# Merging input normalisation, feed-forward network and state-space dynamics of a two-layer recurrent kernel into one stage

## The chip, the cores and the metric

The kernel runs on one core of a Trainium2 chip. The metric is the device time of one execution in microseconds (us), the median of several runs. The engines are TensorE (matmuls; PE, and PEld for its weight loads), VectorE (DVE), ScalarE (ACT), GpSimd (POOL) and SyncE (SP), which here only issues transfers.

## The reference

The input has 4 sequences (batches) of 512 tokens with 256 features. The first layer normalises it and feeds two branches: a Mamba2 block (64 heads of 64, state of 128, convolution over 4 tokens) and a gated feed-forward network whose result gates it. The second layer is attention with routed experts. What the change touches computes, in the reference's terms:

```python
xn = (x - mean) / sqrt(var + 1e-5)                  # layernorm
# feed-forward branch, 1024 inner features
gate0 = silu((silu(xn @ Wg) * (xn @ Wu)) @ Wd)
# dynamics: part of the Mamba2 block, B, C: 128 features, dt: 64 heads
B, C = silu(conv4(xn @ W_B)), silu(conv4(xn @ W_C))
dt = softplus(xn @ W_dt + dt_bias)
cum = cumsum(dt * -exp(A_log))                       # within a chunk
# kept for later: exp(cum), exp(cum[last]), exp(cum[last] - cum),
# and the products of B and C below the diagonal
```

## The kernel before

Tokens lie in 16 tiles of 128; a batch is 4 tiles. Matrix products are made with split operands: each fp32 operand is a high part (a copy on ScalarE) and a low part (the difference, on VectorE), and `split_matmuls` (L47) issues three matmuls for each: high x high, high x low, low x high. Lines L54, L55 and L56 are these three, for every stage.

The program is a row of stages. Each has its own semaphores, a list of instructions for each engine, and a barrier at its end, so nothing of one stage overlaps the next. An engine works its list strictly in order, and waits stand in it. The stages concerned are:

- `constants_phase` (L1174): GpSimd writes an identity and a causal mask.
- `layernorm_phase` (L60), tag `ln`: SyncE loads x in four parts of four tiles. VectorE makes statistics of all 16 tiles, then mean, variance and scales for all at once. Even tiles are normalised on VectorE, odd ones on ScalarE. TensorE transposes them, a pair of tiles (a group g) at a time, and the copies give `xt_hi` and `xt_lo`.
- `gated_ffn_phase` (L161), tag `ffn`: for each batch 8 steps m of 128 inner features. A step is `hidden` (12 matmuls of 512 columns into banks `pg` and `pu`), SiLU (ScalarE, L339), the gated product (VectorE, L391), the high part (ScalarE, L342), the low part (VectorE, L399), and `down` (12 matmuls of 256 columns, accumulating in `po`). `down` of step m follows `hidden` of step m+1; the last of a batch follows its own. At a batch's end ScalarE applies SiLU to `po` and stores it (L355, L333). Weights are loaded in 12 pieces through three raw buffers and split, six pieces ahead of the first step. Batch 0 is written out, batches 1 to 3 are a hardware loop.
- `dynamics_phase` (L420), tag `dyn`: 12 projections (four batches, three blocks of weights) of six matmuls each, convolution by one ScalarE operation and three dependent VectorE taps of `y` (L569, L603), SiLU, B turned and multiplied with C (L526, L530), then the softplus of dt, written out from exp and log (L578 to L636, reciprocal at L631), the scan (L642), exponentials, two fields of tables turned by TensorE (L539), and stores. GpSimd clears the accumulators `out_acc` and `sq_acc` meanwhile, and ScalarE's queue sends `blank`, zeros for a 12.7 MB buffer that a much later stage uses.
- `ssm_phase` (L701) is the state-space part, the largest stage. It begins by reading the stored tables and splitting its first weights. Its code is in pipelines with given lags.

Of the kernel before, what the change touches and what calls it, by code (L numbers as in the profile page):

```python
# [12 lines left out]
P = 128  # L13
# [147 lines left out]
def gated_ffn_phase(nc, tag, mt, wg_dram, wu_dram, wd_dram, xt_hi, xt_lo, gate_out, router=None, residual=None):  # L161

    with ExitStack() as ctx:
        sb = lambda n, s, d=F32: ctx.enter_context(nc.sbuf_tensor(f"{tag}_{n}", s, d))
        sem = ctx.enter_context(phase_semaphores(nc, tag))
        CH = 512  # L170
        TILES = CH // P
        w_hi = sb("w_hi", [P, 2 * KT, mt * P], F32R)
        w_lo = sb("w_lo", [P, 2 * KT, mt * P], F32R)
        wd_hi = sb("wd_hi", [P, mt, DM], F32R)
        wd_lo = sb("wd_lo", [P, mt, DM], F32R)
        RAW = 3
        w_raw = sb("w_raw", [P, RAW, CH])
        h = sb("h", [P, 2, SEQ])
        h_hi = sb("h_hi", [P, 2, SEQ], F32R)
        h_lo = sb("h_lo", [P, 2, SEQ], F32R)  # L180
        og = sb("og", [P, CPB, DM])
        wb = sb("wb", [P, 2, SEQ]) if router else None
        res = sb("res", [P, CPB, DM]) if residual else None
        pg = ctx.enter_context(nc.psum_tensor(f"{tag}_pg", [P, 2, SEQ], F32))
        pu = ctx.enter_context(nc.psum_tensor(f"{tag}_pu", [P, 2, SEQ], F32))
        po = ctx.enter_context(nc.psum_tensor(f"{tag}_po", [P, CPB, 512], F32))
        raw_in = [sem(f"raw_in{i}") for i in range(RAW)]
        w_hi_done, w_lo_done = sem("w_hi_done"), sem("w_lo_done")
        gate_ready, up_ready = sem("gate_ready"), sem("up_ready")
        silu_done = sem("silu_done")  # L190
        up_used = sem("up_used")

        h_ready = sem("h_ready") if router else up_used
        h_hi_done = sem("h_hi_done")
        h_lo_done = sem("h_lo_done")
        down_done = sem("down_done")
        out_used = sem("out_used")
        out_stored = sem("out_stored")
        wb_in = [sem(f"wb_in{i}") for i in range(2)] if router else None
        s_in, x_in, scaled, added = (sem(n) for n in ("s_in", "x_in", "scaled", "added"))  # L200
        block = ctx.enter_context(nc.Block())


        loads = []
        for c in range(mt // TILES):
            cols = slice(c * CH, (c + 1) * CH)
            for s in range(2):
                for k in range(KT):
                    i = s * KT + k
                    loads.append(((wg_dram, wu_dram)[s][k * P:(k + 1) * P, cols], w_hi[:, i, cols], w_lo[:, i, cols]))  # L210
            for m in range(c * TILES, (c + 1) * TILES, CH // DM):
                ms = slice(m, m + CH // DM)
                loads.append((wd_dram.rearrange("(m p) d -> p m d", p=P)[:, ms, :],
                              wd_hi[:, ms, :].rearrange("p m d -> p (m d)"), wd_lo[:, ms, :].rearrange("p m d -> p (m d)")))
        PER = len(loads) * TILES // mt
        batch_of = lambda dram, b: (dram.rearrange("(b t p) d -> b p t d", b=BATCH, p=P)[bass.ds(b, 1)]
                                    .rearrange("b p t d -> (b p) t d"))

        def due(m):
# [25 lines left out]
        def _(sp):  # L245
            def load(n):
                if n >= RAW:
                    sp.wait_ge(w_lo_done, n - RAW + 1)
# [173 lines left out]

# [1756 lines left out]
```

## Time and profile before

| | us |
|---|---|
| Median of 3 runs | 1921.79 (1921.68 to 1921.8) |
| Profiled execution | 1924.18 |
| Its span, first to last instruction | 1922.5 |
| TensorE busy | 1655.3 (86%) |
| VectorE busy | 1375.1 (72%) |
| ScalarE busy | 1408.9 (73%) |
| GpSimd busy | 932.2 (48%) |
| Mean granted TensorE clock | 0.940 |

In a table by stretch, the columns are the stretch, its length, the busy time and number of instructions of PE, PEld, DVE, ACT and POOL, the granted TensorE clock (1.00 is 2.4 GHz, 0.50 is 1.2 GHz), the share in which the DMA engines were busy, and GB/s. In a timeline a row has start, duration, engine, line, operation, output and inputs, shape and count; brackets hold the idle time before it and what ended it. "SPq" and "ACTq" are transfers as issued by that engine. Timeline rows of matmuls overlap, since matmuls are pipelined: the distance between starts is the time that one takes.

### The profile page before, as it was taken

Reading aid. Unit: us, or ns where it says so; the run is one execution under the profiler, and the core shown is the slowest. Engines: PE = TensorE matmul, PEld = TensorE weight load, DVE = VectorE, ACT = ScalarE, POOL = GpSimd, SP = SyncE. Lnnn points to the kernel's source line nnn. Section 1 sums busy time; section 2 is a strip of 40 time slices with the busy share of each in tenths; the row PEclk is TensorE's granted clock in tenths of the full one; section 3 lists DMA queues with packets and bytes.
Section 4 is the critical chain, followed back from the end, with each engine's and each line's share of the span. In section 5 each row is a group of like instructions: output and inputs, shape, how many; then the busy total and the mean of one; then the engine's idle time right before and its main releaser. Section 6 shows DMA issues by size and latency. Waiting matters only on the chain. (4 is left out here: it accounts for less than half of the span.)

```text
span 1922.5 us, 41124 instructions
## 1 busy us (share of the span) xinstructions
PE 1655.3 (86%) x11558; PEld 1388.8 (72%) x11559; DVE 1375.1 (72%) x3085; ACT 1408.9 (73%) x2650; POOL 932.2 (48%) x933
## 2 busy tenths in 40 slices
PE   4997459999999999999999999973289999869990
PEld 3886348888888888888888888862166666648880
DVE  5333849889988899889988898855656867643445
ACT  4333449999999999999999999952166868646761
POOL 0001006777777777777777777770113223235662
PEclk9998779999999999999999999995689999989995
DMA  3002941111111111111111111114133332439736
GB/s 108 14 20 64 233 121 46 35 40 45 47 43 37 41 45 45 34 39 45 45 36 41 45 45 34 30 35 153 31 59 82 89 75 73 96 111 323 247 115 219
DMA packets 155547, 148.33 MB, mean 77 GB/s; under 512 B 53175, under 2 KB 137918, under 8 KB 155330
## 3 DMA queue, kind: packets, MB, share of 16 engines
q1 hardware_dynamic: 123042, 101.34, 20.3%
q10 hardware_dynamic: 24016, 26.67, 5.0%
q0 software_dynamic: 8400, 19.29, 2.8%
q8 instruction: 36, 0.59, 0.1%
q14 instruction: 53, 0.43, 0.1%
HBM read 90.79 MB, written 47.91 MB: 72 GB/s over the span
## 5 line engine op out<-in xcount | busy, mean ns | idle before, releaser
L985 DVE SCALAR_TENSOR_TENSOR ssm_y<-ssm_px,ssm_prm,ssm_y 128x511 f32<-128x511 f32 (+2 forms) x384 | 286.5, 746 | 14.9 <-ACT ssm_y L906 5.9
L1091 POOL TENSOR_TENSOR ssm_h_lo<-ssm_t,ssm_h_hi 128x512 fp32r<-128x512 f32 x128 | 165.8, 1295 | 96.4 <-ACT ssm_h_hi L952 96.4
L1079 POOL TENSOR_TENSOR ssm_t<-ssm_t 128x384 f32<-128x384 f32 x128 | 129.7, 1013 | 131.1 <-DVE ssm_t L1039 131.0
L1003 DVE SCALAR_TENSOR_TENSOR ssm_m_t<-ssm_pd,cb_m 128x512 f32<-128x512 f32 x256 | 175.2, 684 | 12.3 <-ACT ssm_pd L926 11.3
L1575 ACT ACTIVATE at_pe_<-at_sc,at_nm 128x128 f32<-128x128 f32 (+3 forms) x256 | 136.3, 547 | 49.3 <-DVE at_nm L1657 45.5
L926 ACT ACT_TABLE_LOAD x128 | 164.2, 1283 | 2.3
L1097 POOL TENSOR_TENSOR sq_acc<-sq_acc,ssm_sq 128x512 f32<-128x512 f32 x128 | 165.7, 1295 | 0.1
L913 ACT ACT_TABLE_LOAD x127 | 162.9, 1283 | 2.2
L1085 POOL TENSOR_TENSOR ssm_t<-ssm_t,ssm_sg 128x512 f32<-128x512 f32 x128 | 164.3, 1284 | 0.1
L926 ACT ACTIVATE ssm_pd<-ssm_pd 128x512 f32<-128x512 f32 x256 | 149.0, 582 | 8.2 <-PE ssm_pd L828 2.8
L1651 DVE TENSOR_REDUCE at_mx<-at_sc 128x1 f32<-128x128 f32 (+3 forms) x256 | 124.5, 486 | 37.4 <-PE at_sc L1460 35.6
L1070 POOL TENSOR_TENSOR ssm_xw<-ssm_xdt,ssm_tab 128x384 f32<-128x384 f32 x128 | 106.5, 832 | 86.1 <-DVE ssm_xdt L994 86.1
L54 PE MATMUL ssm_po<-ssm_wo_hi,ssm_h_hi 128*128 128x256 f32 x512 | 142.9, 279 | 3.6 <-POOL ssm_h_lo L1091 3.6
L55 PE MATMUL ssm_po<-ssm_wo_lo,ssm_h_hi 128*128 128x256 f32 x512 | 142.6, 278 | 0.0
L56 PE MATMUL ssm_po<-ssm_wo_hi,ssm_h_lo 128*128 128x256 f32 x512 | 142.5, 278 | 0.0
L852 PE MATMUL ssm_pyd<-ssm_m_t,ssm_xdt 128*64 128x128 f32 x2048 | 140.1, 279 | 0.0
L1039 DVE TENSOR_TENSOR ssm_t<-ssm_ps,ssm_er 128x384 f32<-128x384 f32 x128 | 71.3, 557 | 93.6 <-PE ssm_ps L871 93.5
L54 PE MATMUL ssm_px<-xt_hi,ssm_w_hi 128*128 128x512 f32 x256 | 115.1, 450 | 21.6 <-DVE ssm_w_lo L968 15.8
L1029 DVE SCALAR_TENSOR_TENSOR ssm_S<-ssm_S,ssm_tab,ssm_ps 128x64 f32<-128x64 f32 x512 | 119.7, 275 | 7.0 <-ACT ssm_S L938 2.5
L2102 POOL DMA_INDIRECT planes<-moe_y,moe_oid x95 | 92.8, 977 | 62.1 <-issue 30.1
L852 PEld LDWEIGHTS ssm_pyd<-ssm_m_t,ssm_xdt 128*64 128x64 f32 x2048 | 109.2, 136 | 17.2 <-issue 0.7
L1471 PE MATMUL at_tp<-ident,at_pe_ 128*128 128x128 f32 x640 | 114.3, 278 | 4.3 <-ACT at_pt_ L1584 1.1
(335 smaller groups left out, 5122.0 us busy)
## 6 DMA issues: line engine op xcount, KB each, us to landing
ssm_er<-ecum SPq DMA_DIRECT2D x256, 96.0 KB, 2.8
sorted<-blank ACTq DMA_DIRECT2D x1, 12730.0 KB
moe_xr<-sorted SPq DMA_DIRECT2D x23, 536.0 KB
at_stack<-at_split SPq DMA_DIRECT2D x192, 64.0 KB
ssm_w_raw<-in_w_xg SPq DMA_DIRECT2D x16, 512.0 KB, 3.7
moe_pl<-planes SPq DMA_DIRECT2D x32, 256.0 KB, 5.0
ssm_wo_raw<-in_w_out SPq DMA_DIRECT2D x16, 257.0 KB, 3.2
moe_w<-in_f_gate ACTq DMA_DIRECT2D x8, 384.0 KB, 6.0
```

What stands on the lines that cost most here:

```text
L54: pe.matmul(out, w_hi[k], x_hi[k], start=(k == 0 and not seeded), stop=False, skip_group_check=part)
L55: pe.matmul(out, w_hi[k], x_lo[k], start=False, stop=False, skip_group_check=part)
L56: last = pe.matmul(out, w_lo[k], x_hi[k], start=False, stop=(k == n - 1 and not more), skip_group_check=part)
L852: last = pe.matmul(pyd[e * HD:(e + 1) * HD, t], xdt[:, j % R, c * P + e * HD:c * P + (e + 1) * HD], m_t[:, j % R, e, t], start=True, stop= ...
L913: act.activation(sg[:, j, :], pg[:, :], ACT.Silu).then_inc(gate_done, 1)
L926: act.activation(pd[:, :], pd[:, :], ACT.Exp, scale=(1.0, -1.0)[e]).then_inc(exp_done, 1)
L985: dve.scalar_tensor_tensor(y[:, j % 2, i:SEQ], px[:, 0:SEQ - i], prm[:, j, 3 - i:4 - i], y[:, j % 2, i:SEQ], ALU.mult, ALU.add).then_inc(t ...
L1003: dve.scalar_tensor_tensor(m_t[:, j % R, e, :], pd[:, :], 1.0, cb_m[:, c:c + CPB, :].rearrange("p c i -> p (c i)"), ALU.min, ALU.mult)\
L1085: pool.tensor_tensor(h[:, j % R, :], t2[:, j % R, :], sg[:, j, :], ALU.mult).then_inc(h_ready, 1)
L1091: pool.tensor_tensor(h_lo[:, j % 2, :], h[:, j % R, :], h_hi[:, j % 2, :].bitcast(F32), ALU.subtract)\
L1097: pool.tensor_tensor(sq_acc[:, j // 2, :], sq_acc[:, j // 2, :], sq[:, j % 2, :], ALU.add).then_inc(acc_done, 1)
L1575: act.activation(pe_[:, u % 4, 0:n], sc[u % 4][:, 0:n], ACT.Exp, bias=nm[:, i, h:h + 1], accum_out=rs[:, i, h:h + 1]).then_inc(exp_done, 1)
```

## The change

The four stages `constants`, `ln`, `ffn` and `dyn` become one, `front_phase`. It has 32 feed-forward steps n (four batches of 8), all written out, without a loop. `down` of step n-2 follows `hidden` of step n, and the hidden buffers are three instead of two. Only the four tiles of batch 0 are normalised before step 0, and the statistics of the other 12 tiles follow step 0 on VectorE; their normalisation and transposes are in steps 1 to 4 (`TURN_AT`). Weight pieces, 14 with the dynamics' two, are loaded through four raw buffers, four pieces ahead of the first step.

The dynamics are laid between the steps: dt's projections in steps 7 and 8, B and C of the four batches in steps 9, 13, 18 and 23 with taps and SiLU in the two steps that follow, softplus from step 9 to 15 (one or two operations a step, between the gated product and the low part on VectorE), exponentials in 16 and 17, the turned fields in 17 and 21. Two banks, `side`, serve all of this. The softplus buffers lie over x once it is normalised. The clearing of `out_acc` and `sq_acc` moves to the start of the state-space stage on GpSimd. The blank transfer is issued at the end of step 9.

The old phases' removal isn't shown. `statistics`, `scales`, `even_tile`, `high`, `low` and `split_low` do what their namesakes did.

```diff
+def front_phase(nc, x_dram, wg_dram, wu_dram, wd_dram, w_bcdt, conv_bc, dt_prm, ident, causal, xt_hi, xt_lo, b_tok, c_t, cb_m,
+                gate_out, scratch, early, blank, sorted_d):
...
+    MT = INTER // P
+    STEPS, LAG, R = BATCH * MT, 2, 3
+    CH, TILES, RAW, W = 512, 4, 4, 3 * P
...
+        over = x[:, :, :].rearrange("p (i t) d -> p i (t d)", i=4)
+        cum, u, z, av = (over[:, i, :] for i in range(4))
+        last, last_b = sb("last", [P, NT // 2]), dt_t[:, :].rearrange("p (h c) -> p h c", h=HEADS)
...
+        SPLIT_AT = {0: (4, 5), 1: (6, 7), 2: (8, 9), 3: (10,), 4: (11,), 5: (12,), 6: (13,)}
+        TURN_AT = {2: (2, 3), 3: (4, 5), 4: (6, 7)}
+        DT_AT = {7: (0, 1), 8: (2, 3)}
+        CONV_AT = {9: 0, 13: 1, 18: 2, 23: 3}
+        FIELD_AT = {17: 0, 21: 1}
...
+            load_x(0)
+            for n in range(2 * KT):
+                load_weights(n)
+            for b in range(1, BATCH):
+                load_x(b)
...
+            sp.wait_ge(last_out, 32)
+            sp.wait_ge(tr, 2)
+            sp.dma_start(dt_t[:, :],
+                         last_d.rearrange("(a h) c -> a (h c)", a=1).broadcast_to([P, HEADS * NT])).then_inc(last_in, 16)
...
+            sp.wait_ge(ev, 3 * BATCH)
+            sp.dma_start(tab_d, tab[:, :, :, :, :, :].rearrange("p k b f c e -> p (k b f c e)")).then_inc(out_c, 16)
+            sp.wait_ge(out_c, 112)
+            sp.wait_ge(out_stored, 16 * BATCH)
...
+            def turn(g):
+                pe.wait_ge(xn_even, g + 1)
+                pe.wait_ge(xn_odd, g + 1)
+                wait(pe, lo_done, g - 1)
...
+            def project_dt(b):
+                if b == 0:
+                    pe.wait_ge(w_lo_done, DYN + KT)
+                    pe.wait_ge(lo_done, NT // 2)
+                wait(pe, v_ready, b - 1)
+                project(side[b % 2], b, 2, proj_dt)
+
+            def project_bc(b):
+                for s in range(2):
+                    pe.wait_ge(v_ready, BATCH)
+                    if b < 2:
+                        wait(pe, cbe, 2 * (b - 1) + s + 1 if b else 0)
+                    else:
+                        pe.wait_ge(ev, 4 * (b - 2) + 2 * s + 2)
+                    project(side[s], b, s, proj)
...
+            def turn_b(b):
+                pe.wait_ge(bc_ready, 2 * b + 2)
+                pe.wait_ge(taps, 3 * (2 * b + 2))
...
+            def turn_field(f):
+                src, ready = ((dt_t, vec["dt"]), (v, scal["wst"]))[f]
+                pe.wait_ge(ready, 1)
+                for q in range(2):
+                    pe.wait_ge(cbe, 2 * (f + 1) + q + 1)
...
+            pe.wait_ge(const, 4)
+            turn(0)
+            turn(1)
+            for n in range(STEPS + LAG):
+                if n < STEPS:
+                    hidden(n)
+                if n >= LAG:
+                    down(n - LAG)
+                for g in TURN_AT.get(n, ()):
+                    turn(g)
+                for b in DT_AT.get(n, ()):
+                    project_dt(b)
+                if n in CONV_AT:
+                    project_bc(CONV_AT[n])
+                if n - 2 in CONV_AT:
+                    turn_b(CONV_AT[n - 2])
+                if n in FIELD_AT:
+                    turn_field(FIELD_AT[n])
...
+            def silu(n):
+                act.wait_ge(gate_ready, n + 1)
+                wait(act, h_lo_done, n - R + 1)
...
+            def evacuate(b):
+                act.wait_ge(down_done, MT * (b + 1))
+                wait(act, out_stored, 16 * b)
+                act.activation(og[:, :], po[:, :], ACT.Silu).then_inc(out_used, 1)
+                act.wait_ge(out_used, b + 1)
...
+            def conv_silu(b, s):
+                act.wait_ge(taps, 3 * (2 * b + s + 1))
+                if s == 0:
+                    wait(act, cbd, 2 * b)
...
+            def rates():
+                act.activation(a_neg[:, :], dp[:, 1:2], ACT.Exp).then_inc(scal["rate"], 1)
+                act.wait_ge(v_ready, BATCH)
+                act.wait_ge(xn_even, NT // 2)
+                act.wait_ge(turned, NT // 2)
+                act.activation(av, v[:, :], ACT.Abs).then_inc(scal["abs"], 1)
+                act.wait_ge(scal["abs"], 1)
+                act.activation(av, av, ACT.Exp, scale=-1.0).then_inc(scal["exp"], 1)
...
+            deviation(0, slice(0, CPB))
+            split_high(0)
+            odd_tile(0)
+            odd_tile(1)
+            split_high(1)
+            high(0)
+            split_high(2)
+            high(1)
+            split_high(3)
+            for n in range(STEPS):
+                silu(n)
+                if n == 1:
+                    deviation(1, slice(CPB, NT))
+                for i in SPLIT_AT.get(n, ()):
+                    split_high(i)
+                for g in TURN_AT.get(n + 1, ()):
+                    odd_tile(g)
+                if n - 1 in CONV_AT:
+                    conv_silu(CONV_AT[n - 1], 0)
+                if n - 2 in CONV_AT:
+                    conv_silu(CONV_AT[n - 2], 1)
+                if n == 9:
+                    rates()
+                if n == 10:
+                    logarithm()
+                if n == 16:
+                    decays()
+                if n == 17:
+                    state_weights()
+                hidden_high(n)
+                b, m = divmod(n - LAG, MT)
+                if b >= 0 and m == MT - 1:
+                    evacuate(b)
+                for g in TURN_AT.get(n, ()):
+                    high(g)
+                for b in DT_AT.get(n, ()):
+                    take_dt(b)
+                if n in CONV_AT:
+                    conv_first(CONV_AT[n], 0)
+                    conv_first(CONV_AT[n], 1)
+                if n == 9:
+                    act.wait_ge(blank_set, 1)
+                    act.dma_start(sorted_d.rearrange("(p n) c -> p n c", p=P),
+                                  blank[:, :].unsqueeze(1).broadcast_to([P, BLOCKS, ROW])).then_inc(early, 16)
+            evacuate(BATCH - 1)
...
+            def conv_taps(b, s):
+                dve.wait_ge(conv0, 2 * b + s + 1)
+                for j in range(1, 4):
...
+            def softplus(n):
...
+                elif n == 13:
+                    dve.wait_ge(vec["den"], 1)
+                    dve.reciprocal(u, u).then_inc(vec["rec"], 1)
+                    dve.wait_ge(vec["num"], 1)
+                    dve.tensor_tensor(z, z, av, ALU.mult).then_inc(vec["num2"], 1)
+                elif n == 14:
+                    dve.wait_ge(vec["num2"], 1)
+                    dve.wait_ge(vec["rec"], 1)
+                    dve.tensor_tensor(z, z, u, ALU.mult).then_inc(vec["q"], 1)
+                    dve.wait_ge(vec["q"], 1)
+                    dve.scalar_tensor_tensor(dt_t[:, :], v[:, :], 0.0, z, ALU.max, ALU.add).then_inc(vec["dt"], 1)
+                elif n == 15:
+                    dve.wait_ge(vec["dt"], 1)
+                    dve.wait_ge(vec["rate"], 1)
+                    dve.tensor_scalar(v[:, :], dt_t[:, :], a_neg[:, :], None, ALU.mult).then_inc(vec["da"], 1)
+                    dve.wait_ge(vec["da"], 1)
+                    dve.wait_ge(keep_done, 2)
+                    dve.tensor_tensor_scan(cum, keep[:, :], v[:, :], 0.0, ALU.mult, ALU.add).then_inc(vec["cum"], 1)
...
+            statistics(0, 0, 1)
+            scales(0, 0, 1)
+            even_tile(0)
+            even_tile(1)
+            split_low(0)
+            low(0)
+            split_low(1)
+            low(1)
+            split_low(2)
+            split_low(3)
+            for n in range(STEPS):
+                gated(n)
+                if n == 1:
+                    scales(1, 1, BATCH)
+                for i in SPLIT_AT.get(n, ()):
+                    split_low(i)
+                for g in TURN_AT.get(n + 1, ()):
+                    even_tile(g)
+                softplus(n)
+                if n - 1 in CONV_AT:
+                    conv_taps(CONV_AT[n - 1], 1)
+                if n == 24:
+                    take_last()
+                hidden_low(n)
+                if n == 0:
+                    statistics(1, 1, BATCH)
+                for g in TURN_AT.get(n, ()):
+                    low(g)
+                if n in CONV_AT:
+                    conv_taps(CONV_AT[n], 0)
+                if n - 2 in CONV_AT:
+                    take_b(CONV_AT[n - 2])
+                    take_cb(CONV_AT[n - 2])
+                if n in FIELD_AT:
+                    take_field(FIELD_AT[n])
...
+                if isinstance(k, int) and k == 0 and j == 1:
+                    dve.wait_ge(zeroed, 2)
...
+            pool.memset(out_acc[:, :, :], 0.0).then_inc(zeroed, 1)
+            pool.memset(sq_acc[:, :, :], 0.0).then_inc(zeroed, 1)
+            pool.wait_ge(zeroed, 2)
...
-        constants_phase(nc, ident, causal)
-        layernorm_phase(nc, "ln0", x, ident, xt_hi, xt_lo)
-        gated_ffn_phase(nc, "ffn", INTER // P, f0_gate, f0_up, f0_down, xt_hi, xt_lo, gate0)
         with ExitStack() as mamba:
+            early = mamba.enter_context(phase_semaphores(nc, "mamba"))("early")
+            blank = sb(mamba, "blank", [P, ROW])
+            b_tok, c_t, cb_m = sb(mamba, "b_tok", [P, NT, NS]), sb(mamba, "c_t", [P, T]), sb(mamba, "cb_m", [P, NT, P])
+            front_phase(nc, x, f0_gate, f0_up, f0_down, w_bcdt, conv_bc, dt_prm, ident, causal, xt_hi, xt_lo, b_tok, c_t, cb_m,
+                        gate0, scratch, early, blank, sorted_d)
             out_acc, sq_acc = sb(mamba, "out_acc", [P, NT, DM]), sb(mamba, "sq_acc", [P, BATCH, SEQ])
-            with ExitStack() as ssm:
-                early = ssm.enter_context(phase_semaphores(nc, "mamba"))("early")
-                blank = sb(ssm, "blank", [P, ROW])
-                b_tok, c_t, cb_m = sb(ssm, "b_tok", [P, NT, NS]), sb(ssm, "c_t", [P, T]), sb(ssm, "cb_m", [P, NT, P])
-                dynamics_phase(nc, xt_hi, xt_lo, w_bcdt, conv_bc, dt_prm, ident, causal, b_tok, c_t, cb_m, scratch,
-                               out_acc, sq_acc, early, blank, sorted_d)
-                ssm_phase(nc, xt_hi, xt_lo, w_xg, w_out, prm, ident, b_tok, c_t, cb_m, scratch, out_acc, sq_acc, early)
+            ssm_phase(nc, xt_hi, xt_lo, w_xg, w_out, prm, ident, b_tok, c_t, cb_m, scratch, out_acc, sq_acc, early)
             x1_sb = sb(mamba, "x1_sb", [P, NT, DM])
             mamba_output_phase(nc, x, gate0, out_acc, sq_acc, x1_sb, x1)
             layernorm_phase(nc, "ln1", None, ident, xt_hi, xt_lo, x=x1_sb, xn_dram=xn1)
```

## Rows read from the trace of the kernel before

**Rows 1.** F.
```profile
PE 1655.3 (86%) x11558; PEld 1388.8 (72%) x11559; DVE 1375.1 (72%) x3085; ACT 1408.9 (73%) x2650; POOL 932.2 (48%) x933
```

**Rows 2.** T.
```profile
33.80:175.20 141.40, 137.69 (x768) 119.73 (x768) 50.47 (x74) 48.36 (x77) 0.00 (x0) 1.00 0.08 28
175.20:259.40 84.20, 29.75 (x136) 22.89 (x136) 50.81 (x70) 29.54 (x37) 9.46 (x10) 0.70 0.83 219
```

**Rows 3.** L.
```profile
PE dyn_pt L539 <- DVE dyn_dt_t L636: 17.0, 1, 17.0
```

**Rows 4.** T.
```profile
2.65 2.10 SPq L89 DMA_DIRECT2D ln_x<-in_x  x4
...
6.63 5.83 DVE L103 BATCH_NORM_STATS2 ln_stats<-ln_x 128x6 f32<-128x256 f32 x16 [6.63 <-DMA ln_x<-in_x]
12.50 1.17 DVE L106 BATCH_NORM_AGGREGATE ln_mv<-ln_stats 128x2 f32<-128x6 f32 x16
...
15.40 1.94 PE L136 MATMUL ln_pt<-ident,ln_xn 128*128 128x128 f32 x8 [15.40 <-DVE ln_xn L121]
16.52 0.60 ACT L155 ACTIVATE xt_hi<-ln_pt 128x512 fp32r<-128x512 f32 x1 [0.78 <-PE ln_pt L136]
...
33.84 0.79 PE L54 MATMUL ffn_pg<-xt_hi,ffn_w_hi 128*128 128x512 f32 x1 [7.84 <-DVE ffn_w_lo L374]
```

**Rows 5.** T.
```profile
165.70 0.60 ACT L339 ACTIVATE ffn_h<-ffn_pg 128x512 f32<-128x512 f32 x1 [1.37 <-PE ffn_pg L56]
...
169.88 0.60 ACT L339 ACTIVATE ffn_h<-ffn_pg 128x512 f32<-128x512 f32 x1 [1.37 <-PE ffn_pg L56]
...
174.87 0.28 PE L56 MATMUL ffn_po<-ffn_wd_hi,ffn_h_lo 128*128 128x256 f32 x1
...
180.33 0.37 SPq L475 DMA_DIRECT2D dyn_w_raw<-in_w_bcdt  x1
...
253.42 0.38 SPq L765 DMA_DIRECT2D ssm_w_raw<-in_w_xg  x1
...
259.46 0.79 PE L54 MATMUL ssm_px<-xt_hi,ssm_w_hi 128*128 128x512 f32 x1 [15.76 <-DVE ssm_w_lo L968]
```

**Rows 6.** T.
```profile
189.22 0.39 PE L54 MATMUL dyn_pp<-xt_hi,dyn_w_hi 128*128 128x512 f32 x1
...
190.62 0.40 PE L54 MATMUL dyn_pp<-xt_hi,dyn_w_hi 128*128 128x512 f32 x1
...
208.78 0.60 PE L526 MATMUL dyn_pt<-ident,dyn_b_t 128*128 128x128 f32 x4
...
210.11 0.60 PE L526 MATMUL dyn_pt<-ident,dyn_b_t 128*128 128x128 f32 x4
```

**Rows 7.** G.
```profile
L391 DVE TENSOR_TENSOR ffn_h<-ffn_pu,ffn_h 128x512 f32<-128x512 f32 x32 | 22.1, 691 | 64.4 <-PE ffn_pu L56 58.5 <-ACT ffn_h L339 5.9
...
L603 DVE SCALAR_TENSOR_TENSOR dyn_y<-dyn_pp,dyn_cp,dyn_y 128x511 f32<-128x511 f32 x8 | 6.0, 745 | 7.7 <-ACT dyn_y L569 7.7
```

**Rows 8.** T.
```profile
213.49 1.28 ACT L580 ACT_TABLE_LOAD   x1
...
222.72 6.55 DVE L631 RECIPROCAL dyn_u<-dyn_u 128x1024 f32<-128x1024 f32 x1
...
233.69 2.29 DVE L642 TENSOR_TENSOR_SCAN dyn_cum<-dyn_keep,dyn_v 128x1024 f32<-128x1024 f32 x1
```

**Rows 9.** T.
```profile
267.00:270.00 3.00, 1.73 (x8) 1.06 (x6) 1.75 (x3) 1.99 (x4) 0.00 (x0) 1.00 0.29 51
270.00:273.00 3.00, 2.45 (x7) 1.92 (x8) 0.49 (x1) 1.18 (x1) 0.00 (x0) 0.67 0.00 0
```

**Rows 10.** T.
```profile
181.65 3.51 POOL L504 MEMSET out_acc<- 128x4096 f32 x1
...
184.01 0.60 ACTq L555 DMA_DIRECT2D sorted<-blank  x1
...
278.93 0.83 POOL L1070 TENSOR_TENSOR ssm_xw<-ssm_xdt,ssm_tab 128x384 f32<-128x384 f32 x1 [21.59 <-DVE ssm_xdt L994]
```

More of the change, by code:

```diff
@@ L741, in ssm_phase @@
                  "t2_done t1_done hs_done h_ready sq_done acc_done out_done oacc_done "
-                 "flags_done rows_set relu_done wo_hi_done h_hi_done h_lo_done")
+                 "flags_done rows_set relu_done zeroed wo_hi_done h_hi_done h_lo_done")
         (w_in, wo_in, w_hi_done, w_ready, wo_ready, x_ready, g_ready, conv0_done, taps_done, gate_done, xs_ready,
@@ L745, in ssm_phase @@
          t2_done, t1_done, hs_done, h_ready, sq_done, acc_done, out_done, oacc_done,
-         flags_done, rows_set, relu_done, wo_hi_done, h_hi_done, h_lo_done) = map(sem, names.split())
+         flags_done, rows_set, relu_done, zeroed, wo_hi_done, h_hi_done, h_lo_done) = map(sem, names.split())
         prm_in, tab_in = ([sem(f"{n}{b}") for b in range(L)] for n in ("prm_in", "tab_in"))
@@ L1171, in _ @@
                     dve.tensor_tensor(x[:, t, :], x[:, t, :], g[:, t, :], ALU.add).then_inc(added, 1)
-def constants_phase(nc, ident, causal):
-    with ExitStack() as ctx:
-        ready = ctx.enter_context(phase_semaphores(nc, "const"))("ready")
-        block = ctx.enter_context(nc.Block())
-        @block.gpsimd
-        def _(pool):
-            pool.memset(ident[:, :], 0.0).then_inc(ready, 1)
-            pool.memset(causal[:, :], 1.0).then_inc(ready, 1)
-            pool.wait_ge(ready, 2)
-            pool.affine_select(out=ident[:, :], in_=ident[:, :], compare_op=ALU.not_equal, fill=1.0, base=0,
-                               pattern=[[-1, P]], channel_multiplier=1).then_inc(ready, 1)
-            pool.affine_select(out=causal[:, :], in_=causal[:, :], compare_op=ALU.is_ge, fill=0.0, base=0,
-                               pattern=[[1, P]], channel_multiplier=-1).then_inc(ready, 1)
 HN, HW = 16, 16
```

716 lines of the change are left out of this document (279 added, 437 removed).

## The prediction

> **What bounds it now.** The page's first part comes first: TensorE is the busiest engine, 86% of the span [rows 1]. That average hides the stages the change touches, so the table by stretch is next. In the feed-forward network TensorE is busy 137.7 of 141.4 us: its own matmuls bound that stretch. From there to the first matmul of the state-space stage it is busy 29.8 of 84.2 us [rows 2]. The list of waits names one reason, a 17.0 us wait for VectorE's softplus chain [rows 3]. The timeline then shows the other loss: no feed-forward matmul before 33.84 us [rows 4]. What ends last is thus TensorE in the middle and serial chains at both ends; the change puts the chains beside the bound part.
>
> I follow TensorE's queue from the span's start to the first state-space matmul, at 259.46 us before [rows 5]; behind it only one item changes.
>
> **Start.** The constants' own stage goes, so the first load of x is issued near 0.8 us instead of 2.65. The first load landed 3.98 us after issue [rows 4]: 4.8. Four statistics at 5.83/16 = 0.36 us make 1.5, four aggregates at 1.17/16 make 0.3: 6.6. From the last aggregate, 13.67, to the first transpose, 15.40, is 1.7: 8.3. Transposes to the start of their copy took 1.12 us (15.40 to 16.52) [rows 4]. VectorE then runs in order: split 0, low 0, split 1, low 1. ScalarE has split 1 and split 2 ahead of its two copies of about 0.6 us and ends the second at 11.35, and low 1 ends at 12.2. The first matmul starts at **12.25** (bounds: 11 and 14, by the weights' landing).
>
> **Work on TensorE.** A step's period is (169.88 - 165.70) = 4.18 us [rows 5]; 32 steps 133.8. Six large matmuls take 190.62 - 189.22 = 1.40 [rows 6], so the hidden products' twelve are 2.8 of it and the down product 1.4. What the old stretch had beyond that, 141.4 - 133.8 = 7.6 us [rows 2], was its slow first steps and, four times, a last down product waiting for its own hidden step's low part. The latter waits go: two steps lie between, and at the end the down products of steps 29 and 30 (2.8 us) cover the three operations of 0.6 to 0.7 that the last low part needs. Added: 12 projections at 1.40 make 16.8; four blocks of B turned and C times B at 210.11 - 208.78 = 1.33 make 5.3; two turned fields, half such work each by count, about 1.0: 2.0; six later groups of input transposes at about 0.45: 2.7 [rows 6]. Sum 26.8. The first step runs at the lower clock: its first matmul took 0.79 us before [rows 4], where the same shape takes 0.39 in the middle of a stage [rows 6]; at half the clock its 2.8 us become some 5.2: 2.4 more.
>
> **Waits that the mixing makes.** Each engine works its list in order, so I walked the lists step by step. Prices: SiLU 0.60, gated product 0.69, a tap 0.75 (three chained 2.3), a table load 1.28; 128x1024 operations I estimate at 1.2 on VectorE and 1.1 on ScalarE, from twice the columns of the rows with 0.69 and 0.60 [rows 5, 7, 8]. Five places where TensorE's next item isn't ready:
> 1. Step 2, first later transposes: VectorE does 12 statistics and aggregates after step 0 (12 x 0.36 + 12 x 0.07 = 5.3), which holds back the second gated product; then scales, two weight splits, an even tile. Even tile ready at 28.5, TensorE there at 24.2: **4.2**. If VectorE were ahead: 0.
> 2. Step 3, transposes 4 wait for low 2 behind ScalarE's reloads: **1.5**.
> 3. Step 11, turning B of batch 0. With step 9's start as zero, ScalarE runs SiLU, Exp's table, rates, Abs and Exp (to 5.7), high part, SiLU's table, evacuation (to 8.7), two conv starts (to 10.8), and the issue of the blank transfer. The taps of C end at 16.4. ScalarE by then is in Ln, high part and SiLU's table again, and gives the last SiLU of C at 18.6; TensorE is there at 15.3: **3.3**.
> 4. Step 15, turning B of batch 1. VectorE's step 13 holds the reciprocal, 6.55 us [rows 8], then a product of 1.2, the low part, and three taps; step 14 gated product, two operations of 1.2, and three taps. SiLU of C ends at 44.5; TensorE is there at 39.4: **5.1**.
> 5. Step 18: down of step 16 needs batch 1's product evacuated, behind Exp for the state weights and a table reload: **1.3**.
> The scan (2.29 us [rows 8]) in step 15 is absorbed: turned B is then needed only two steps on. Batches 2 and 3 meet no such work; the walk finds nothing. Sum 15.4. Bounds: 0 if the two-step lag hides all; 30 if each wait is double, since a late gated product also delays the next step.
>
> **Clock.** After an idle stretch TensorE's matmuls can run at 1.2 GHz: in 270 to 273 us the granted clock is 0.67, after 3 us in which it was busy for 1.73, at 1.00 [rows 9]. A slow spell as long as that window costs half of it, 1.5. Waits 1 and 4 are like it. I take **1.5** for both together (0 to 6). The Trainium skill, "TensorE: Matmul & The Clock Gate", section "HAM oscillation — how this bites in real kernels", says that bursts of matmuls between waits pay the fall and return of the clock every time; the trace agrees in part: it has such a fall [rows 9], but keeps 1.00 over the whole feed-forward stretch with its waits between batches [rows 2]. By it the sum would be 4 to 6 us higher; that is a rival below.
>
> **Table switches.** The interleaving adds about eight loads of ScalarE's tables; one is 1.28 us, and the following Exp starts at once [rows 8]. The Trainium skill, "ScalarE: Activation LUTs", section "What ACT_TABLE_LOAD costs", gives a drain beside the load, 2.66 us in all for a switch. The trace has 1.3 here. With four switches ahead of wait 3 the page's figure would lengthen it by some 5 us; I keep the row's.
>
> **End of stage.** 12.25 + 133.8 + 26.8 + 2.4 + 15.4 + 1.5 = 192.2. From the last down matmul to the next stage's first instruction was 175.14 to 180.33 = 5.2 us (evacuation, store and barrier) [rows 5]: kept. The other stage ends (constants, normalisation, dynamics with its tables' store) go. From the state-space stage's first instruction to its first matmul was 259.46 - 253.42 = 6.0 [rows 5]: kept. So 203.4 instead of 259.5: **56.1 us saved.**
>
> **Moved without price.** The two memsets, 3.5 us and, with half the columns, about 1.8 [rows 10], now stand in GpSimd's queue of the state-space stage, behind the flags and ahead of its pipeline. GpSimd was idle 21.6 us before its first item at 278.93 [rows 10], so they fit; without that cover they would cost 5.3. VectorE's new wait for them has its first accumulation behind it, six slots in. The 12.7 MB blank transfer, issued on ScalarE's queue at 184.0 before [rows 10], is issued near 75 us; together with the rest 219 GB/s were moved there [rows 2], so about 54 us, to about 130. The store of batch 1's gate stands behind it in the same queue, issued near 124; the next evacuation that needs it comes at about 155. SyncE's queue: the row stores follow step 17, the load of the last decays waits for the turned dt, and its user is step 24; the tables' store, near 158, is behind nothing late and has 30 us of cover. If that cover were gone it would cost its former 7 us.
>
> **Sum.** The profiled execution took 1924.18 us with a span of 1922.5; the median of the runs is 1921.79, 2.4 below it. 1924.18 - 56.1 = 1868.1 profiled, **1866 us** for the median.
>
> **Rivals.**
> A. The lag hides the waits. VectorE and ScalarE are busy about 50 of 141 us in the feed-forward stretch [rows 2], so on average they have room. Then waits and clock, 16.9, mostly go: 1850 to 1853. Against it: the reciprocal alone is longer than one and a half steps.
> B. The clock falls at each of four long waits and stays for about 3 us: 1.5 each, 6 in all, and waits behind them grow with it; with the page's rule above: 1870 to 1875. For it: the slow stretch [rows 9]. A softplus chain that lags more, each of waits 3 and 4 doubled, gives 8.4: 1874.
> C. Slower than before: TensorE stays at 1.2 GHz through the mixed steps. A step at the lower level nearly doubles, 3.5 to 4 us more, as the first one shows. 56.1/3.75 = 15 of 32 steps at the lower level would eat the gain, and 20 give 1941. Place: steps 0 to 19, where side work and waits are. Against it: dynamics' own projections, amid the waits of their stretch, ran at full clock, 1.40 for six [rows 6].
> D. It doesn't do what it says: the chain's end (tables' store) still ends the stage. It would need to be 30 us later than walked; that gives 1872 if 5 us past the last store.
>
> **How the numbers follow.** The forecast, 1858 to 1869, 0.52; A 0.17; B 0.22; D 0.04; C 0.01; something between (start later by the landing of x or weights, 1869 to 1873) 0.04. Low 1853 cuts part of A, high 1876 the tail of B, D and C. No change is anything within 0.2%, 3.8 us; none of the cases but part of C is near it: faster 0.98, same 0.01, slower 0.01.
>
> **What would show it.** First feed-forward matmul at 11 to 14 us. TensorE's waits in the stage: for a VectorE normalised tile near 24 us, for SiLU of C at steps 11 and 15 (3 and 5 us), for the evacuation at step 18. The stretch of the last 7 steps at 4.18 each. First state-space matmul at 200 to 207 us; from there on everything the same to within 2 us. Wrong would be: waits above 25 us in total or at places not named, a granted clock under 0.95 over the stage, or a different time behind the first state-space matmul.

## The result and the profile after

The changed kernel took **1873.64 us** (median of 4 runs, 1872.39 to 1875.22) against 1921.8 before: ratio 0.974, 95% interval 0.9728 to 0.9752. That is 48.2 us faster where about 56 were forecast; it lies inside the range and 7.6 us above the forecast of 1866. The profiled execution took 1872.85 us with a span of 1870.9.

The first part of the page after, to be read beside [rows 1]:

```profile
PE 1650.9 (88%) x11559; PEld 1387.5 (74%) x11559; DVE 1375.9 (74%) x3089; ACT 1412.0 (75%) x2656; POOL 934.1 (50%) x933
```

TensorE's busy time fell by 4.4 us only; its share rose from 86 to 88% because the span shrank around it. Busy time was not what the change removed; idle time was.

TensorE's queue from start to the state-space stage, which answers to [rows 4, 5]. This is the timeline after (start, duration, engine, line, operation; in brackets the idle time before it and its releaser):

```profile
12.11 0.79 PE L54 MATMUL ffn_pg<-xt_hi,ffn_w_hi 128*128 128x512 f32 x1 [1.76 <-DVE xt_lo L600]
...
16.62 0.39 PE L54 MATMUL ffn_pg<-xt_hi,ffn_w_hi 128*128 128x512 f32 x1
...
26.91 1.97 PE L344 MATMUL ffn_side<-ident,ffn_x 128*128 128x128 f32 x8 [3.11 <-DVE ffn_x L594]
...
46.56 0.60 ACT L462 ACTIVATE ffn_h<-ffn_pg 128x512 f32<-128x512 f32 x1 [1.48 <-PE ffn_pg L56]
...
50.80 0.60 ACT L462 ACTIVATE ffn_h<-ffn_pg 128x512 f32<-128x512 f32 x1 [1.48 <-PE ffn_pg L56]
...
81.53 0.66 PE L402 MATMUL ffn_side<-ident,ffn_b_t 128*128 128x128 f32 x4 [2.61 <-ACT c_t L494]
...
107.13 0.66 PE L402 MATMUL ffn_side<-ident,ffn_b_t 128*128 128x128 f32 x4 [4.33 <-ACT c_t L494]
...
123.52 0.36 PE L54 MATMUL ffn_po<-ffn_wd_hi,ffn_h_hi 128*128 128x256 f32 x1 [1.13 <-ACT ffn_og L472]
...
191.94 0.28 PE L56 MATMUL ffn_po<-ffn_wd_hi,ffn_h_lo 128*128 128x256 f32 x1
...
197.55 0.38 SPq L789 DMA_DIRECT2D ssm_w_raw<-in_w_xg  x1
...
208.58 0.79 PE L54 MATMUL ssm_px<-xt_hi,ssm_w_hi 128*128 128x512 f32 x1 [16.36 <-DVE ssm_w_lo L992]
```

The first feed-forward matmul is at 12.11 us instead of 33.84, the first of the state-space stage at 208.58 instead of 259.46: 50.9 us. Behind it the profiled spans leave 1663.0 before and 1662.3 after. So nearly the whole result lies ahead of that matmul, and so does the error of the profiled execution.

The list of waits of TensorE in 12 to 210 us after (total, times, longest), where [rows 3] had one of 17.0:

```profile
PE ssm_px L54 <- DVE ssm_w_lo L992: 16.4, 1, 16.4
PE ffn_side L402 <- ACT c_t L494: 6.9, 2, 4.3
PE ffn_side L344 <- DVE ffn_x L594: 3.1, 1, 3.1
PE ffn_pg L54 <- DVE xt_lo L600: 1.8, 1, 1.8
PE ffn_po L54 <- ACT ffn_og L472: 1.1, 1, 1.1
```

And the stretches after (length, then busy time of PE, PEld, DVE, ACT, POOL, granted clock, DMA share, GB/s), for [rows 2]:

```profile
12.00:27.00 15.00, 11.78 (x49) 9.52 (x50) 11.34 (x39) 7.68 (x13) 0.00 (x0) 0.96 0.29 97
27.00:46.00 19.00, 19.00 (x101) 16.74 (x102) 14.11 (x25) 13.64 (x25) 0.00 (x0) 0.85 0.17 50
...
64.00:82.00 18.00, 15.39 (x86) 13.10 (x85) 8.68 (x14) 15.12 (x20) 0.00 (x0) 1.00 0.55 157
82.00:105.00 23.00, 20.80 (x118) 17.83 (x116) 21.11 (x21) 6.75 (x11) 0.00 (x0) 1.00 1.11 298
105.00:125.00 20.00, 16.74 (x92) 14.54 (x93) 14.09 (x20) 13.43 (x16) 0.00 (x0) 0.91 0.91 250
125.00:160.00 35.00, 35.00 (x198) 30.26 (x197) 19.98 (x32) 12.86 (x21) 0.00 (x0) 1.00 0.17 45
160.00:192.00 32.00, 32.00 (x198) 28.44 (x196) 12.53 (x21) 9.88 (x16) 0.00 (x0) 1.00 0.17 66
```

From 125 to 192 us TensorE is busy all of the time at a granted clock of 1.00: the merged stage is bound by matmuls there, as forecast. The last down product starts at 191.94 and ends near 192.2, where 192.2 was forecast. The forecast's gap from there to the first state-space matmul was 11.2 us; it is 16.4. The missing 5.2 us show at the start of the state-space stage:

```profile
201.40 3.51 POOL L1136 MEMSET out_acc<- 128x4096 f32 x1
201.49 6.44 DVE L1085 TENSOR_SCALAR ssm_other<-ssm_flags 128x512 fp32r<-128x512 f32 x4 [2.18 <-POOL ssm_flags L1133]
204.84 1.81 POOL L1137 MEMSET sq_acc<- 128x2048 f32 x1
207.85 1.28 DVE L992 TENSOR_TENSOR ssm_w_lo<-ssm_w_raw,ssm_w_hi 128x512 fp32r<-128x512 f32 x2
```

The four copies of the mask (L1085), which are L1059 before, take 6.44 us. Before, they took 1.43:

```profile
257.37 1.43 DVE L1059 TENSOR_SCALAR ssm_other<-ssm_flags 128x512 fp32r<-128x512 f32 x4 [2.18 <-POOL ssm_flags L1107]
```

In the change they start 0.09 us after the first of the two clears and end 1.3 us after the second. The low part of the weights (L992), on which the first matmul waits, is queued behind them on VectorE.

### The profile page after: what moved, and what is told of

It reads as the page before. It is cut to its first block and busy times, and to the rows that moved or that the text cites. A ratio compares the mean times of both kernels' runs of the same rounds, so it can differ in the third digit from the quotient of the medians.

```text
span 1870.9 us, 40963 instructions
## 1 busy us (share of the span) xinstructions
PE 1650.9 (88%) x11559; PEld 1387.5 (74%) x11559; DVE 1375.9 (74%) x3089; ACT 1412.0 (75%) x2656; POOL 934.1 (50%) x933
## 5 line engine op out<-in xcount | busy, mean ns | idle before, releaser
L54 PE MATMUL ssm_px<-xt_hi,ssm_w_hi 128*128 128x512 f32 x256 | 115.1, 450 | 21.8 <-DVE ssm_w_lo L992 16.4
```

What stands on the lines that cost most here:

```text
L54: pe.matmul(out, w_hi[k], x_hi[k], start=(k == 0 and not seeded), stop=False, skip_group_check=part)
```

## Experiments

Theory: the clears that were moved into the state-space stage stall VectorE, 5 us on the path; the four waits ahead of it come from VectorE's load. Rivals are stated with each run. The first state-space matmul ("first matmul" below) measures the front free of what happens later; whole times of one kernel spread by 3 to 7 us. It has a spread of its own: the first two runs below leave the code ahead of the last down product as it is in the change and have the same 11.2 us of waits there, yet that product ends at 194.2 and 193.7 us, against 192.2 in the change. The same matmuls ran at a slower pace (the run on the later convolution has the rows). So differences of up to 2 us at the first matmul show nothing by themselves; the waits and the gap before it, which repeat to 0.1 us, are the firmer measure.

**One clear late.** `sq_acc` is cleared after the ninth `rows_set`, the last of the row copies' signals.

```diff
             pool.memset(out_acc[:, :, :], 0.0).then_inc(zeroed, 1)
+            pool.wait_ge(rows_set, 9)
             pool.memset(sq_acc[:, :, :], 0.0).then_inc(zeroed, 1)
```

> Only the clearing of sq_acc (1.81 us) is put behind VectorE's nine preparations; the clearing of out_acc (3.51 us) stays where the change put it. Theory, that a GpSimd memset holds up VectorE's tensor_scalar until it ends: the group of four tensor_scalars that took 6.44 us shrinks by 1.8 to about 4.6, and the first state-space matmul starts 14.6 us after the last down matmul's end instead of 16.4. Rival, that the four are slow for another reason (placement of their tiles, the stores still in flight): they stay at 6.4 and the gap at 16.4.

Measured: 1873.53 us, one run. Timeline of that kernel:

```profile
203.37 3.51 POOL L1136 MEMSET out_acc<- 128x4096 f32 x1
...
203.46 4.70 DVE L1085 TENSOR_SCALAR ssm_other<-ssm_flags 128x512 fp32r<-128x512 f32 x4 [2.18 <-POOL ssm_flags L1133]
208.08 1.28 DVE L992 TENSOR_TENSOR ssm_w_lo<-ssm_w_raw,ssm_w_hi 128x512 fp32r<-128x512 f32 x2
208.22 1.81 POOL L1138 MEMSET sq_acc<- 128x2048 f32 x1 [1.33 <-DVE ssm_other L1085]
...
208.81 0.80 PE L54 MATMUL ssm_px<-xt_hi,ssm_w_hi 128*128 128x512 f32 x1 [14.62 <-DVE ssm_w_lo L992]
```

The copies take 4.70, the gap is 14.62: both as the theory had them, and the 1.7 us that went is close to the 1.81 of the clear that was put off. The first matmul isn't earlier than in the change (208.58), since the last down product ended 2.0 us later, for the reason given above. In the same rows the low part of the weights runs beside the second clear for 1.14 us and still takes 1.28 us, as in the change, where no clear ran beside it.

**Both clears late.**

```diff
+            pool.wait_ge(rows_set, 9)
             pool.memset(out_acc[:, :, :], 0.0).then_inc(zeroed, 1)
```

> Both clearings wait for VectorE's nine preparations, so they run beside the split of the first weights (tensor_tensor) and later. Theory: the four tensor_scalars are back at 1.43 us, the gap before the first state-space matmul falls from 16.4 to about 11.4, and the kernel gains 5.0 us on the changed kernel (1868.6 us). The low parts of the weights, tensor_tensors, are not held. Rival 1, any VectorE work is held by a memset: the split waits instead and the gap stays near 16. Rival 2, another reason: 6.44 and 16.4 stay.

Measured: 1870.01 us (1867.26 to 1871.61), ratio 0.9719 (0.9702 to 0.9735), where before took 1923.73 on that chip.

```profile
203.00 1.43 DVE L1085 TENSOR_SCALAR ssm_other<-ssm_flags 128x512 fp32r<-128x512 f32 x4 [2.18 <-POOL ssm_flags L1133]
204.35 1.28 DVE L992 TENSOR_TENSOR ssm_w_lo<-ssm_w_raw,ssm_w_hi 128x512 fp32r<-128x512 f32 x2
204.49 3.51 POOL L1137 MEMSET out_acc<- 128x4096 f32 x1 [1.52 <-DVE ssm_other L1085]
...
205.08 0.80 PE L54 MATMUL ssm_px<-xt_hi,ssm_w_hi 128*128 128x512 f32 x1 [11.36 <-DVE ssm_w_lo L992]
```

Copies 1.43 again, gap 11.36 (forecast of the change: 11.2). So 5.0 of the 5.2 us missed at this place are the clears' position. The clear now starts 0.06 us after the copies end (1.52 is how long GpSimd had waited for them), and beside it the low part of the weights keeps its 1.28. The first matmul comes 3.5 us earlier than in the change, not 5.0, as the last down product ended 1.5 us later. The whole time alone would not settle it: the interval of the ratio overlaps the change's (0.9728 to 0.9752).

**The clears moved alone, in the kernel before.** The two memsets leave dynamics' list and stand in the state-space stage's, with the semaphore `zeroed`; nothing else changes.

```diff
-            pool.memset(out_acc[:, :, :], 0.0).then_inc(zeroed, 1)
-            pool.memset(sq_acc[:, :, :], 0.0).then_inc(zeroed, 1)
...
+            pool.memset(out_acc[:, :, :], 0.0).then_inc(zeroed, 1)
+            pool.memset(sq_acc[:, :, :], 0.0).then_inc(zeroed, 1)
+            pool.wait_ge(zeroed, 2)
```

> The kernel before with only the two clearings moved from the dynamics stage to the start of the state-space stage. Theory: the same hold-up, the four tensor_scalars take 6.4 us instead of 1.43, and the kernel is 5.0 us slower than before (1926.8 us). Rival, that the hold-up comes from the merged stage: within 1 us of before.

Measured: 1927.81 us (1926.45 to 1931.03), ratio 1.0028 (1.0017 to 1.0039): slower with nothing merged, by 4.1 us between the medians and by 3.3 to 7.5 us by the interval; 5.0 were expected.

```profile
258.64 3.51 POOL L1110 MEMSET out_acc<- 128x4096 f32 x1
258.73 6.44 DVE L1059 TENSOR_SCALAR ssm_other<-ssm_flags 128x512 fp32r<-128x512 f32 x4 [2.17 <-POOL ssm_flags L1107]
...
265.83 0.79 PE L54 MATMUL ssm_px<-xt_hi,ssm_w_hi 128*128 128x512 f32 x1 [21.03 <-DVE ssm_w_lo L966]
```

The same 6.44, and a gap of 21.03 us before the first matmul instead of 15.76 [rows 5], 5.3 more. The price belongs to this one move, not to the merged stage.

**The convolution later.** Batch 1's taps leave the reciprocal's neighbourhood.

```diff
-        CONV_AT = {9: 0, 13: 1, 18: 2, 23: 3}
-        FIELD_AT = {17: 0, 21: 1}
+        CONV_AT = {9: 0, 15: 1, 19: 2, 24: 3}
+        FIELD_AT = {18: 0, 22: 1}
```

> The changed kernel with batch 1's convolution laid in step 15 instead of 13 (batches 2 and 3 in 19 and 24, the turned fields in 18 and 22), so that its taps don't stand behind the reciprocal. Theory, that TensorE's 4.3 us wait in step 15 is the taps behind the reciprocal of step 13: the wait goes, and with it the low-clock spell behind it (1.8 us): 5 to 6 us less than the changed kernel, about 1868. Rival, that VectorE's work in steps 13 to 17 is too much wherever the taps stand: a wait of 3 to 4 us comes back at a down product or in step 17, and the time stays within 2 us.

Measured: 1876.55 us (1874.68 to 1879.74), ratio 0.9757 (0.974 to 0.9774). First matmul at 209.78, 1.2 later than in the change. The rival was right. VectorE of that kernel, and TensorE's wait:

```profile
107.64 2.31 DVE L618 SCALAR_TENSOR_TENSOR ffn_y<-ffn_side,ffn_cp,ffn_y 128x511 f32<-128x511 f32 x3
109.88 0.68 DVE L606 TENSOR_TENSOR ffn_h<-ffn_pu,ffn_h 128x512 f32<-128x512 f32 x1
110.47 1.22 DVE L682 TENSOR_TENSOR ffn_v<-ffn_x 128x1024 f32<-128x1024 f32 x1
111.60 2.31 DVE L618 SCALAR_TENSOR_TENSOR ffn_y<-ffn_side,ffn_cp,ffn_y 128x511 f32<-128x511 f32 x3
...
117.05 1.12 PE L402 MATMUL ffn_side<-ident,ffn_b_t 128*128 128x128 f32 x4 [4.07 <-ACT c_t L494]
```

The wait moved from 107 to 117 us and is 4.07 instead of 4.33. VectorE's list still runs without a gap up to the taps: between the two groups of taps stand a gated product and the difference of the decays (L682). Moving the taps moves the wait. TensorE's waits of that kernel add up to 10.2 us instead of 11.2, so the later first matmul isn't their work. The clock is lower from 105 to 125 us, here (first row) as in the second run (second row), which has the convolution where the change has it:

```profile
105.00:125.00 20.00, 15.93 (x79) 13.82 (x79) 13.88 (x17) 14.49 (x19) 0.00 (x0) 0.83 0.74 208
...
105.00:125.00 20.00, 15.80 (x80) 13.62 (x80) 14.60 (x21) 12.83 (x15) 0.00 (x0) 0.83 0.87 241
```

Both have 0.83 where the change has 0.91, so the later convolution isn't shown to have cost anything. The interval of the ratio overlaps the change's too.

**No reciprocal.** The result then lacks the division in softplus' small-argument branch (a copy of eight columns stands there), so its step rates are not the reference's. The reciprocal took 6.54 us in the change, at 90.75.

```diff
-                    dve.reciprocal(u, u).then_inc(vec["rec"], 1)
+                    dve.tensor_copy(u[:, 0:8], u[:, 8:16]).then_inc(vec["rec"], 1)
```

> The change with dynamics' reciprocal (6.54 us of VectorE in step 13) replaced by a copy of eight columns, so that the step rates are not the reference's. Theory (VectorE's load before the turning of B, not its order): the wait of TensorE for c_t in step 15 (4.3 us) goes, the one of step 11 (2.6 us) stays, being ahead of the reciprocal; front waits fall from 11.1 to about 6.8 and the first ssm matmul comes 4 to 5 us earlier, at 204 to 205. Rival (ScalarE's chain with its table loads sets the turning): the 4.3 us wait stays within 1 us, first ssm matmul at 207.5 or later.

Measured: 1869.19 us, one run.

```profile
79.65 1.10 PE L402 MATMUL ffn_side<-ident,ffn_b_t 128*128 128x128 f32 x4 [2.60 <-ACT c_t L494]
...
102.94 0.66 PE L402 MATMUL ffn_side<-ident,ffn_b_t 128*128 128x128 f32 x4 [0.41 <-ACT c_t L494]
...
202.81 0.80 PE L54 MATMUL ssm_px<-xt_hi,ssm_w_hi 128*128 128x512 f32 x1 [16.36 <-DVE ssm_w_lo L992]
```

The wait of batch 1 falls from 4.33 to 0.41, that of batch 0, ahead of the reciprocal, stays 2.60. VectorE's load is shown as the cause of the one: without the reciprocal's 6.54 us, 3.9 of its 4.33 go. The first matmul comes 5.8 us earlier, against 4 to 5 expected. The wait gave 3.9, a wait of 0.9 came up at the transposes of step 3, and the stretches show where the clock gave the rest:

```profile
27.00:46.00 19.00, 18.13 (x107) 15.56 (x106) 13.58 (x24) 14.03 (x26) 0.00 (x0) 1.00 0.16 46
...
105.00:125.00 20.00, 18.87 (x104) 15.89 (x103) 13.08 (x19) 15.46 (x19) 0.00 (x0) 1.00 1.04 297
```

The stretch of 27 to 46 us is at 1.00 here and at 0.85 in the change, though both kernels run the same instructions up to step 13 (88 us). So that part was chance; the convolution's run, the same code there too, had 0.91. It is one execution, and its whole time is not set against the change's.

**Statistics early.** Of the 12 later statistics, which stand behind step 0 in the change, 8 go ahead of the loop.

```diff
             split_low(3)
+            tile_stats(range(CPB, 3 * CPB))
             for n in range(STEPS):
...
-                    statistics(1, 1, BATCH)
+                    statistics(1, 1, BATCH, 3 * CPB)
```

> The changed kernel with eight of the twelve later statistics put ahead of the first gated product, where VectorE was idle for 3.6 us. Theory, that the wait for a normalised tile near 24 us is these statistics, and the low-clock spell of 27 to 46 us (0.85 granted, 2.9 us) follows from it: the wait falls from 3.1 to under 0.5 and the spell goes, 5 to 6 us less than the changed kernel. Rival, that the spell has another cause: only 2.8 us less. Rival 2, that ScalarE's reload of the Sqrt table bounds it: no more than 1 us less.

Measured: 1873.83 us (1872.94 to 1876.58), ratio 0.9736 (0.972 to 0.9751).

```profile
24.57 1.09 PE L344 MATMUL ffn_side<-ident,ffn_x 128*128 128x128 f32 x8 [0.49 <-DVE ffn_x L597]
...
30.77 1.23 PE L344 MATMUL ffn_side<-ident,ffn_x 128*128 128x128 f32 x8 [0.89 <-DVE xt_lo L603]
...
206.43 0.80 PE L54 MATMUL ssm_px<-xt_hi,ssm_w_hi 128*128 128x512 f32 x1 [16.37 <-DVE ssm_w_lo L996]
```

The wait at step 2 (3.11) becomes 0.49 and 0.89, and the first matmul comes at 206.43, 2.15 earlier. Of these, 1.8 are the waits; the rest is within the spread. The stretch of 27 to 46 us is at 1.00, but that of 64 to 82 us at 0.91, so the 5 to 6 us expected did not come. The whole time doesn't show even the 2: the profiled execution, the slowest of the four at 1876.58, has 1668.5 us behind that matmul, against 1662.3. I could place 3 of these 6 us: GpSimd waits 12.32 instead of 9.44 us at the barrier ahead of the routed experts. Before, and in the first four runs above, it waits 9.4 to 9.7 at that barrier; without the reciprocal, with lag one and in the two kernels with several edits it waits 12.3. Each is seen in one execution. Why the wait has two lengths stays open, but whole times can differ by these 2.9 us beside the edits.

**Lag one.** `LAG = 1` instead of 2: the down product one step behind.

> The changed kernel with the down product one step behind instead of two. Theory, that the lag of two hides most of the mixing on the down products: with one, waits for the low part appear in steps 1, 9, 10, 13, 14, 16 and 17 and the waits in steps 11 and 15 shrink by part of it; TensorE's waits in the stage rise from 11 to 20 to 30 us, the kernel is 8 to 18 us slower than the changed one. Rival, that the lag does little because the same VectorE work ends last anyway: within 3 us.

Measured: 1878.12 us (1876.4 to 1879.9), ratio 0.9763 (0.9747 to 0.9778). First matmul at 209.53. Its waits on the down product:

```profile
PE ffn_po L54 <- DVE ffn_h_lo L611: 10.9, 5, 4.1
```

The waits for `c_t` and for the even tile are gone, and five for the low part of h, 10.9 us, are there instead. With the longer lag the same lateness of VectorE and ScalarE shows at another instruction; TensorE's waits are 12.3 us in all with lag one and 11.2 with two, so the longer lag is worth 1.1. Neither expectation held: not 20 to 30 us of waits, and the median is 4.5 slower than the change's, of which the longer barrier can be 2.9.

**All three edits, and the two that paid.** Both clears late, eight statistics early, and in the first of the two kernels the later convolution.

> Clearings late, convolution later and statistics early together. If each of the three causes is as told, their gains add up: 5.0 + 5.5 + 5.5 = 16 us less than the changed kernel, 1857 to 1859. If waits only move, less than 10.

Measured: 1868.75 us (1867.71 to 1871.17), ratio 0.9712 (0.9698 to 0.9726); first matmul at 202.03, 6.6 earlier than in the change, of which the profiled whole kept 2.5 (span 1868.4); the 16 us expected did not come, and the barrier was the longer one. The later convolution alone had the slower median, within the spread; the next kernel leaves it out.

> Both clears late (as in the second run) and eight of the twelve statistics ahead of the loop (as in the fifth), the convolution's steps as in the change. Theory: the two savings lie at different places and add: first ssm matmul at 208.6 - 5.0 - 2.2 = about 201.4 to 203, gap before it 11.3, and a median of about 1867 to 1868 where the version with the later convolution gave 1868.75, since the later convolution costs about 1 us. Rival: what is saved in front is given back behind (the version with all three edits kept 1866.4 us behind its first ssm matmul minus 202.0, that is 1666.4, against 1662.3 in the change): then 1870 or more, no better than the clears alone (1870.01).

Measured: **1866.41 us** (1864.27 to 1867.95), ratio 0.9698 (0.9684 to 0.9711), against 0.974 (0.9728 to 0.9752) of the change; before took 1924.15.

```profile
200.83 0.79 PE L54 MATMUL ssm_px<-xt_hi,ssm_w_hi 128*128 128x512 f32 x1 [11.35 <-DVE ssm_w_lo L996]
```

First matmul at 200.83: 7.75 earlier than the change's, of which the gap gave 5.0, as in the second run, and the waits 1.8, as with the early statistics; the rest is within the spread. They add. Behind it lie 1663.7 us, against the change's 1662.3, although this kernel had the longer barrier. This is the fastest kernel here.

## Why the prediction was right, and where it wasn't

The mechanism held: TensorE bound the middle, chains lay at both ends, and laying them beside matmuls took 50.9 us off the front, with 0.7 us of difference behind it. One of the prediction's own signs failed: the first state-space matmul, forecast at 200 to 207, is at 208.58. Point by point:

- **Start**: 12.25 forecast, 12.11 measured.
- **Work on TensorE**: 133.8 + 26.8 + 2.4 = 163.0. From 12.11 to 192.22, less 11.2 of waits and 4.6 of slow clock (below), is 164.3. A step is 50.80 - 46.56 = 4.24 us, not 4.18, which over 32 steps is 1.9. The down product keeps its 1.43; the hidden products' twelve matmuls are 0.06 longer. Why stays open. The first step, for which 2.4 was added, took 16.62 - 12.11 = 4.51 for its twelve matmuls instead of 2.8, so 1.7 more. In the other merged kernels the same twelve took 4.17 to 5.29, in the one before 5.33.
- **Waits**: 15.4 forecast, 11.2 measured: 3.1 (4.2) at step 2; none (1.5) at step 3; 2.6 (3.3) and 4.3 (5.1) at the turning of B; 1.1 (1.3) at the evacuation. All four are at the places named, each somewhat shorter. The wide operations that I priced at 1.2 and 1.1 us took 1.16 to 1.23 and 1.04, so prices aren't the reason; which part of the walk is too long was not traced. Runs show the cause of two: VectorE's statistics at step 2 and its reciprocal at 107 us. For the one of 2.6 us and the evacuation's none isolates it.
- **Clock**: 1.5 forecast. At 0.85 over 19 us and 0.91 over 20, with half speed as the low level, TensorE was slow for 5.7 and 3.6 us and lost 2.8 and 1.8, together 4.6. The granted clock fell in the wait for step 2's late input and 0.7 us behind the one that ended at 107.13; behind the evacuation's wait near 123 us it stayed 1.00. The prediction named these two places, priced one slow spell at 1.5 and took that once for both. The Trainium skill's rule that the prediction cites ("TensorE: Matmul & The Clock Gate", section "HAM oscillation — how this bites in real kernels"), by which each burst between waits pays for the fall, has the trace with it at these places, and against it at the wait of 81.53 us, where both stretches beside it had 1.00. Not in every execution, though: the second run, the same code up to there, has its 2.6 us wait at the same place and then a fall, to 0.62 from 81 to 85 us; six other runs have one there too:

```profile
82.00:105.00 23.00, 21.77 (x113) 18.50 (x111) 19.62 (x18) 6.32 (x10) 0.00 (x0) 0.93 1.09 293
```

Two errors of 3 to 4 us, waits and clock, thus nearly cancelled: that the 192.2 came out exact was luck.

- **Table switches**: the switch at 121.06 us (load 1.28) has its activation at 122.35, at once, as before (load at 213.49, activation at 214.79).
- **End of stage**: 5.3 against 5.2. The order of the transfers held too. (12.7 MB at 219 GB/s would be 58 us, where the prediction has 54; in the change 298 GB/s were moved from 82 to 105 us, and nothing waited for it.) The store of the tables was issued 31 us ahead of the last down product's end and cost nothing, so rival D is out.
- **The step that failed most** is "Moved without price". I put the clears at nothing because GpSimd was idle 21.6 us there [rows 10]. That was the cover for GpSimd, and it was enough; what I did not ask is whom GpSimd's work disturbs. The clears hold VectorE's mask copies from 1.43 to 6.44, and the low part of the weights is queued behind. The text even gave the right price, 5.3, under the wrong condition (cover gone).
- **Rivals**: A (the lag hides the waits) fell: 11.2 us of waits stayed, and lag one has only 1.1 more. B (1870 to 1875) gave the right number for another reason: of its clock term about 3 of 4.5 us came true, its doubled waits did not, and 5 of the 7.6 us missed were the clears. C didn't occur: in the change no stretch of the mixed steps is under 0.85.

The terms close: +5.2 (gap) - 0.1 (start) + 1.3 (work) - 4.2 (waits) + 3.1 (clock) make 5.3, and the profiled first matmul is 208.58 - 203.4 = 5.2 late. The profiled executions differ from the forecast by 4.8 (1872.85 - 1868.1); about 3 more of the median's miss are in how medians stand to profiled executions: before, the median lies 2.4 below; after, 0.8 above. That part is the spread of runs.

## What to carry to other kernels

When work moves to an engine that is idle at its new place, ask which other engine runs beside it, and what is queued behind that engine's instruction; a cheap spot is where the neighbour does nothing that the first matmul waits for. A wait made by an engine's load moves with the instruction that shows it: taking load away (6.5 us of reciprocal, or eight statistics put where VectorE was waiting) took 3.9 and 1.8 us of waits, reordering (later taps, another lag) changed them by about 1 each. Measure a front edit at the first instruction behind the front, since the whole time spreads more than the edit is worth, and check the waits there: that instruction too moved by 2 us between executions with the same code ahead of it.

## What the hardware showed

- **VectorE is held by a GpSimd memset, but not for every operation.** Four `tensor_scalar` copies of 128x512 took 1.43 us alone, 4.70 beside one clear of 3.51, and 6.44 beside two (3.51 and 1.81): each time what they lost is about the clears' length. Of the four only the first is long, and it ends within 0.3 us of the second clear's end; in the change the tile's record has 406 ns for the shortest, 413 for the median and 5440 for the longest. With one clear the longest is 3700. A `tensor_tensor` beside the clear took its usual 1.28 for two. The Trainium skill, "SBUF — State Buffer", section "Who interferes with whom", says that VectorE's copy, cast and tensor_scalar forms can take the port pair that it shares with GpSimd, as an exclusive lock, and that a tensor_tensor is held only by a GpSimd operation that reads SBUF. Both halves agree with these rows; that the lock is the cause was not isolated further.
- **The pace of the same matmuls differs between executions**: 27 to 46 us had a granted clock of 0.85, 0.91 and 1.00 in three kernels that are identical up to there, the first step's twelve matmuls took 4.17 to 5.29 us in the merged kernels, and behind the same 2.6 us wait the clock stayed at 1.00 or fell to 0.62. The granted clock doesn't show the slow first step: it reads 1.00 from 12 to 16 us in the change, while the matmuls there start 0.43 us apart instead of 0.23.
